# Masks on ScalarE and a new order of the step in a graph attention and expert kernel

## The chip, the cores and the metric

The kernel runs as one program on one core of a Trainium2 chip. The metric is the device time of one execution in microseconds, the median over several executions. The engines are TensorE (PE for its matmuls, PEld for its weight loads), VectorE (DVE), ScalarE (ACT), GpSimd (POOL) and SyncE (SP).

## The reference, cut to what matters

A block of a graph network over 6250 nodes of 256 values and 206250 edges sorted by destination: graph attention, linear attention with a feed-forward layer, and a mixture of 8 experts of which each node uses two.

```python
xn = layernorm(x)
# 1. graph attention: one score an edge, softmax over the edges of a destination
q = tanh(xn @ Wq + bq); k = xn @ Wk + bk               # 25 columns each
w = sum(q[s] * k[d], axis=1) / 5
ew = exp(w - segment_max(w, d)[d])
g = segment_sum((ew / segment_sum(ew, d)[d])[:, None] * xn[s], d)
# 2. linear attention over all nodes, then a feed-forward layer of 1024
kv, k_sum = einsum(phi(k), v), phi(k).sum()
x1 = layernorm(xn + (phi(q) @ kv) / (phi(q) @ k_sum) @ Wo + bo) * g1 + b1n
m = layernorm(x1 + relu(x1 @ W1 + b1) @ W2 + b2) * g2 + b2n
x = x + g + m
# 3. router over 8 experts, the best two with weights that sum to one
t = layernorm(x)
p = softmax(t @ router.T); combine = top2(p), normed
out = x + t + sum(combine[:, e] * (gelu(t @ w1[e] + eb1[e]) @ w2[e] + eb2[e]) for e in range(8))
```

## The kernel before

Nodes are cut into 49 blocks of 128. Each block has 36 tiles of 128 edges. GpSimd gathers one tile with one indirect DMA (line 606), 36 for a block, into one of two buffers; a group of gathers of block s waits until the aggregation of block s-2 has used the tiles that it replaces (`M["wu"]`).

After a startup (norms, node table, sums for the linear attention, the front of block 0 and its aggregation) the kernel runs a pipeline. Step s holds, on every engine, four kinds of work:

- **aggregation of block s**: `w0` to `w8` on ScalarE (lines 690 to 703: four tiles each, exp of a bias minus 2^100 times a mask) and `a0` to `a8` on TensorE (line 894); `mg`, `mh` on VectorE take out the sums (1310 to 1321), and ScalarE has a small `mg` between them (line 708);
- **dense part of block s-1**: `q`, `qphi`, `att`, `attT`, `o`, `x1T`, `f1a`, `f1b`, `f2a`, `f2b`, `xmT`, `lg`, `rt`, the hidden layers of four pairs of experts `h0` to `h3`, their second layers `y0` to `y3`, sums on VectorE `s0` to `s3`, and `cT`, `cb2` for the experts' second bias;
- **late part of block s-2**: `y2`, `y3`, `s2`, `s3` and the store;
- **front of block s+1**: `br` (segment breaks and local destinations), `e0` to `e5` (one-hot compares), `f0` to `f5` (masks), `k0` to `k5` (scores of six tiles each, TensorE then VectorE), `g1` to `g4` (segment maxima by scans on VectorE, with a small transpose on TensorE ahead of each).

The order of the work is written out by hand: the list `ORDER` (line 71) names the stages, and each engine goes through the same list and issues its own part of every stage that it has (`in_order`, line 373). Startup uses two other lists, `AHEAD` and `FIRST`. The last block's dense part runs with the same `ORDER` and nothing beside it.

VectorE's norms are single stages: `o` is the first norm with what follows it (1449 to 1459), `f2b` is the second and the third norm (1461 to 1469). Each norm ends in three Newton steps of two small instructions (1395, 1396). A mask is one VectorE instruction over six tiles of 128x128 (line 1242), which writes 1 where an edge's destination isn't the row's node.

Matmul results lie in eight banks. The hidden layers use `b_d[1]`, `b_d[2]`, `b_d[1]`, `b_d[2]` for the four pairs (line 1008), so that `h2` waits for the gelu of `h0` and `h3` for that of `h1`; `cT` and `cb2` write `b_d[1]` too. The bank `b_e` holds two sums of the startup and then nothing.

Of the kernel before, what the change touches and what calls it, by code (L numbers as in the profile page):

```python
# [10 lines left out]
BF16 = mybir.dt.bfloat16  # L11
# [3 lines left out]
ALU = mybir.AluOpType  # L15
# [48 lines left out]
ORDER = """e0 q qphi w0 y2 e1 w1 s2 att e2 y3 w2 s3 br a0 attT e3 k0 w3 a1 o e4 k1 w4 a2 k2 e5 w5 a3 k3 w6 a4 k4 x1T w7 a5 k5  # L64
           f1a g1 f1b w8 g2 f2a g3 f2b g4 a6 f0 a7 f1 a8 mg xmT f2 lg mh h0 rt f3 h1 h2 f4 y0 cT h3 f5 cb2 s0 y1 s1""".split()
# [47 lines left out]
def graph_block(nc, xpad, src_t, dst_t, dst_n, dst_w, dst_e, rowvec, kvvec, qkvec, colvec, wqk, wq, wkv, wo, w1, w2, rw, ew1, ew2, eb2, out):  # L113
    ctx = ExitStack()
    with ctx:
# [45 lines left out]
        dloc = sb("dst_local", [P, CH], BF16)  # L161
# [98 lines left out]
        b_c = b_d[1]  # L260
# [373 lines left out]
        def _(act):  # L634
# [55 lines left out]
            def weights(s, par, G, q, first=False):  # L690
                if q == 0:
                    act.wait_ge(G["eb"][0], at(G["eb"], s))
                    if G is V:
                        nc.scalar.activation(sm[:, par, 5:6], sm[:, par, 4:5], ACT.Exp).then_inc(G["es"][0], 1)

                if q >= RING:
                    act.wait_ge(G["wu"][0], at(G["wu"], s, q - RING + 1))
                elif not first:
                    act.wait_ge(G["wu"][0], at(G["wu"], s - 1, NP - RING + q + 1))
                for j in range(q * PT, (q + 1) * PT):  # L700
                    ins = nc.scalar.activation(wgt[:, j % (RING * PT), :], farm[:, j, :], ACT.Exp,  # L701
                                               bias=ebias[:, par, j:j + 1], scale=-BIG)
                ins.then_inc(G["w"][0], 1)

# [9 lines left out]
            def dense_parts(b):  # L714
# [26 lines left out]
                def gelu(p):  # L741
                    act.wait_ge(d_eh[0], at(d_eh, b, p + 1))
                    for e in range(2):
                        for m in range(2):
                            c = V_EB1 + (2 * p + e) * 2 + m
                            ins = nc.scalar.activation(hex_[p][:, e, m, :],  # L746
                                                       b_d[1 + p % 2][:, (2 * e + m) * P:(2 * e + m + 1) * P],
                                                       ACT.Gelu, bias=cv[:, c:c + 1])
# [27 lines left out]
        def _(pe):  # L776
# [155 lines left out]
            def dense_parts(b, par, h, merged, late):  # L932
# [6 lines left out]
                def p_q():  # L939
                    if b == 0:  # L940
                        pe.wait_ge(s_wload, 16 * 9)

                        pe.wait_ge(s_kvm, 1)
                    else:

                        pe.wait_ge(d_eu[0], at(d_eu, b - 1, 1))
                    pe.wait_ge(d_xl[par], h * 16 + 16)
                    for m in range(2):
                        for c in range(2):
                            ins = pe.matmul(b_d[1][:, m * P:(m + 1) * P], s_wq[:, c, m * P:(m + 1) * P], xl[:, par, c, :],  # L950
                                            start=(c == 0), stop=(c == 1))
                    ins.then_inc(d_q[0], 1)
# [48 lines left out]
                def hidden(p):  # L1001
                    if p >= 2:

                        pe.wait_ge(d_eg[0], at(d_eg, b, p - 1))
                    for e in range(2):
                        for m in range(2):
                            for c in range(2):
                                ins = pe.matmul(b_d[1 + p % 2][:, (2 * e + m) * P:(2 * e + m + 1) * P],  # L1008
                                                s_e1[:, 2 * p + e, c, m * P:(m + 1) * P], xt[:, c, :],
                                                start=(c == 0), stop=(c == 1))  # L1010
                    ins.then_inc(d_eh[0], 1)
# [50 lines left out]
        def _(dve):  # L1062
# [161 lines left out]
            def block_edges(s, place, seen, G):  # L1224
# [3 lines left out]
                if G is M:  # L1228
# [8 lines left out]
            def mask(g, G, replaced=None):  # L1237
                tiles = slice(g * GT, (g + 1) * GT)
                if replaced is not None:

                    dve.wait_ge(M["w"][0], at(M["w"], replaced, (g * GT + GT - 1) // PT + 1))
                v.tensor_tensor(farm[:, tiles, :], iota_b[:, :].unsqueeze(1).broadcast_to([P, GT, P]),  # L1242
                                dloc[:, tiles].unsqueeze(2).broadcast_to([P, GT, P]), ALU.not_equal).then_inc(G["far"][0], 1)
# [25 lines left out]
            def front(s, par, h):  # L1269
# [32 lines left out]
                parts.update({f"f{g}": (lambda g=g: mask(g, M, s - 1 if s else None)) for g in range(NG)})  # L1302
# [22 lines left out]
            def further(k, b, c):  # L1325
# [5 lines left out]
                for g in range(NG):  # L1331
                    mask(g, V)
                    compare(k, 0, 2, k, node_id[:, bass.ds(b, 1)], V, g)
# [47 lines left out]
            def layer_norm(tick, wait, link, src, k, mid=None, g=None):  # L1381
# [41 lines left out]
            def dense_parts(b, par, h):  # L1423
# [25 lines left out]
                def norm_1():  # L1449
                    dve.wait_ge(d_o[0], at(d_o, b))  # L1450
                    link(v.tensor_tensor(y1, b_d[1][:, 0:D], y1, ALU.add))
                    _, r = layer_norm(tick, wait, link, y1, 0, x1, rv[:, R_G1:R_G1 + D])
                    v.scalar_tensor_tensor(x1, x1, r, rv[:, R_B1:R_B1 + D], ALU.mult, ALU.add).then_inc(d_x1[0], 1)
                    dve.wait_ge(d_x1[0], at(d_x1, b))

# [5 lines left out]
                def norm_2_3():  # L1461
# [30 lines left out]
                def add_early(p):  # L1492
                    add_experts(b, p, link)
# [3 lines left out]
                def add_b2():  # L1497

# [4 lines left out]
                parts.update({"qphi": q_phi, "att": attention, "o": norm_1, "f2b": norm_2_3, "lg": logits,  # L1503
# [60 lines left out]
```

## Time and profile before

| what | value |
|---|---|
| median of 3 runs | 2997.9 us (2995.2 to 2997.9) |
| time of the profiled execution | 2993.4 us |
| its span | 2991.4 us |
| matmul busy | 2548.3 us, 85% |
| weight load busy | 2163.0 us, 72% |
| VectorE busy | 2047.0 us, 68% |
| GpSimd busy | 1740.8 us, 58% |
| ScalarE busy | 1239.9 us, 41% |
| mean granted clock of TensorE | 0.917 |

Read it in this order. The shares say which engine could be the bound; the stretches say whether all of the span looks alike, which it does from about 270 us to 2890 us: one pattern that repeats with every step. So a single step is read from the timeline, and what is found there counts 47 times. The clock column says in which stretch TensorE ran at 2.4 GHz (1.00) and in which partly at 1.2 GHz (towards 0.5).

### The profile page before, as it was taken

To read this page: it belongs to the slowest core of one execution; us is meant where nothing else is said; L and a number is where in the kernel's file an instruction comes from. 1 tells how busy PE (TensorE), PEld (TensorE's weight loads), DVE (VectorE), ACT (ScalarE), POOL (GpSimd) and SP (SyncE) were. 2 spreads that over 40 slices of the span, in tenths; PEclk is the share of its full clock that TensorE was granted. 3 is DMA by queue.
4 is the path that set the end of the run, shared out by engine and by line. 5 is a ranking of instruction groups with operands and counts; after the bars stand their busy time and mean duration, and the time that the engine had idled before them with its cause. 6 is when DMAs were issued, how large, how long until landed. Compare 5 with 4: busy or idle time off the path is not lost.

```text
span 2991.4 us, 44565 instructions
## 1 busy us (share of the span) xinstructions
PE 2548.3 (85%) x14755; PEld 2163.0 (72%) x14756; DVE 2047.0 (68%) x6252; ACT 1239.9 (41%) x3806; POOL 1740.8 (58%) x1782
## 2 busy tenths in 40 slices
PE   6588888888888888888888888888888888888897
PEld 6355777777777777777777777777777777777776
DVE  6445767767767767777777677677677677677664
ACT  4244344344344344343343443443443443443442
POOL 1573656656656656656656656656656656656600
PEclk6799999999999999999999999999999999999998
DMA  9763444444444444454444444444444444444500
GB/s 249 261 224 107 124 127 135 126 134 129 123 138 125 125 137 127 125 136 127 123 138 125 124 137 127 124 137 127 123 138 124 128 134 128 127 134 126 121 18 4
DMA packets 180690, 392.08 MB, mean 131 GB/s; under 512 B 57660, under 2 KB 116136, under 8 KB 173672
## 3 DMA queue, kind: packets, MB, share of 16 engines
q0 software_dynamic: 84880, 257.04, 31.9%
q1 hardware_dynamic: 87608, 117.31, 13.0%
q10 hardware_dynamic: 7968, 14.83, 1.7%
q8 instruction: 119, 1.95, 0.3%
q14 instruction: 115, 0.94, 0.1%
HBM read 367.65 MB, written 21.39 MB: 130 GB/s over the span
## 4 chain that ended last, share of the span: by engine, by line
PE 66%; DVE 27%; issue 3%; DMA 2%; ACT 1%; SPq 0%; DVEq 0%; ACTq 0%
PE bank_d L1008 15%; PE bank_agg L894 14%; PE bank_agg L915 6%; PE bank_d L988 6%; PE bank_d L981 6%; PE bank_d L915 6%; DVE ln_small L1395 4%; DVE far_mask L1242 3%; PE bank_d L838 3%; DVE ln_small L1396 2%; DVE ln_small L1384 2%; PE bank_scores L848 2%; DVE block_rows L1405 2%; PE bank_d L998 2%; PE bank_d L970 1%
## 5 line engine op out<-in xcount | busy, mean ns | idle before, releaser
L606 POOL DMA_INDIRECT gathered_rows<-node_table,src_idx x1764 | 1732.4, 982 | 1029.0 <-issue 547.1
L894 PE MATMUL bank_agg<-gathered_rows,weights 128*128 128x258 f32 x3528 | 891.9, 403 | 2.9 <-ACT weights L701 2.9
L894 PEld LDWEIGHTS bank_agg<-gathered_rows,weights 128*128 128x128 f32 x3528 | 677.2, 199 | 99.7 <-ACT weights L701 3.7
L701 ACT ACTIVATE weights<-far_mask,exp_bias 128x128 f32<-128x128 bf16 x1764 | 550.9, 391 | 135.7 <-PE bank_agg L894 135.7
L1008 PE MATMUL bank_d<-xn_t,w_expert 128*128 128x128 f32 x3136 | 471.0, 322 | 0.0
L1008 PEld LDWEIGHTS bank_d<-xn_t,w_expert 128*128 128x128 f32 x3136 | 460.7, 237 | 6.3
L1242 DVE TENSOR_TENSOR far_mask<-iota_b,dst_local 128x768 bf16<-128x768 bf16 x294 | 269.9, 956 | 3.5
L746 ACT ACTIVATE h_ff<-bank_d,col_vectors 128x128 f32<-128x128 f32 x588 | 168.0, 368 | 208.0 <-PE bank_d L1008 208.0
L708 ACT ACTIVATE softmax_cols<-softmax_cols 128x1 f32<-128x1 f32 x49 | 9.9, 203 | 568.2 <-DVE softmax_cols L1316 568.2
L848 PEld LDWEIGHTS bank_scores<-block_keys,onehot_t 128*128 128x128 bf16 x1764 | 101.1, 101 | 184.4 <-DVE onehot_t L1249 135.2
L848 PE MATMUL bank_scores<-block_keys,onehot_t 128*128 128x78 bf16 x1764 | 114.8, 203 | 125.0 <-DVE score_products L1259 117.5
L1500 DVE TENSOR_TENSOR block_rows<-bank_d,block_rows 128x256 f32<-128x256 f32 x49 | 20.8, 425 | 291.1 <-PE bank_d L1031 291.1
L717 ACT ACTIVATE xn_t<-bank_d 128x256 f32<-128x256 f32 x147 | 55.6, 378 | 340.5 <-PE bank_d L936 340.5
L988 PE MATMUL bank_d<-w_ff,h_ff 128*128 128x256 f32 x784 | 194.7, 391 | 0.0
L981 PE MATMUL bank_d<-xn_t,w_ff 128*128 128x128 f32 x1568 | 194.1, 279 | 0.5 <-ACT xn_t L717 0.5
L1263 DVE TENSOR_REDUCE scores<-score_products 128x6 f32<-128x450 f32 x294 | 182.8, 622 | 10.0
L981 PEld LDWEIGHTS bank_d<-xn_t,w_ff 128*128 128x128 f32 x1568 | 184.4, 193 | 1.3 <-ACT xn_t L717 0.9
L915 PE MATMUL bank_d<-w_expert,h_ff 128*128 128x256 f32 x784 | 185.3, 379 | 0.0
L1259 DVE TENSOR_TENSOR score_products<-bank_scores,gathered_rows 128x450 f32<-128x450 f32 x294 | 181.0, 616 | 0.0
L998 PE MATMUL bank_d<-w_router,xn_t 128*128 128x8 f32 x196 | 45.6, 343 | 156.2 <-ACT xn_t L717 156.2
L732 ACT ACTIVATE h_ff<-bank_d,col_vectors 128x128 f32<-128x128 f32 x392 | 112.1, 369 | 158.7 <-PE bank_d L981 158.7
L998 PEld LDWEIGHTS bank_d<-w_router,xn_t 128*128 128x128 f32 x196 | 41.0, 291 | 168.0 <-ACT xn_t L717 168.0
(230 smaller groups left out, 3371.3 us busy)
## 6 DMA issues: line engine op xcount, KB each, us to landing
onehot_t<-dst_row SPq DMA_DIRECT2D x49, 1152.0 KB, 6.2
gathered_rows<-node_table,src_idx POOLq DMA_INDIRECT x1764, 2.8
own_rows<-node_table SPq DMA_DIRECT2D x49, 128.5 KB
block_x<-xn_turned SPq DMA_DIRECT2D x49, 128.0 KB, 2.7
xn_t_loaded<-xn_turned SPq DMA_DIRECT2D x49, 128.0 KB, 2.3
block_x<-in_xpad SPq DMA_DIRECT2D x49, 128.0 KB, 2.6
block_x<-node_table SPq DMA_DIRECT2D x49, 128.0 KB, 3.4
out<-result SPq DMA_DIRECT2D x49, 128.0 KB
```

Source lines behind the costliest of these rows:

```text
L606: nc.gpsimd.indirect_dma_start(out=rows[:, par, j, :], out_offset=None, in_=table, in_offset=bass.IndirectOffsetOnAxis(ap=src_i[:, place, ...
L701: ins = nc.scalar.activation(wgt[:, j % (RING * PT), :], farm[:, j, :], ACT.Exp, bias=ebias[:, par, j:j + 1], scale=-BIG)
L746: ins = nc.scalar.activation(hex_[p][:, e, m, :], b_d[1 + p % 2][:, (2 * e + m) * P:(2 * e + m + 1) * P], ACT.Gelu, bias=cv[:, c:c + 1])
L848: ins = pe.matmul(b_s[g % 2][:, j * KEYS:(j + 1) * KEYS], onehot[:, par, g * GT + j, :], kcur[:, par, :], start=True, stop=True)
L894: ins = pe.matmul(b_a[:, 0:n], wgt[:, j % (RING * PT), :], rows[:, par, j, 0:n], start=(j == 0), stop=(j == CH - 1))
L915: ins = pe.matmul(b_y[p][:, e * D:(e + 1) * D], hex_[p][:, e, m, :], s_e2[:, 2 * p + e, m, :], start=(m == 0), stop=(m == 1))
L981: ins = pe.matmul(b_d[1 + half][:, m % 4 * P:(m % 4 + 1) * P], s_w1[:, c, m * P:(m + 1) * P], xt[:, c, :], start=(c == 0), stop=(c == 1))
L988: ins = pe.matmul(b_d[0][:, 0:D], hff[:, m, :], s_w2[:, m, :], start=(m == 0), stop=(m == FC - 1))
L1008: ins = pe.matmul(b_d[1 + p % 2][:, (2 * e + m) * P:(2 * e + m + 1) * P], s_e1[:, 2 * p + e, c, m * P:(m + 1) * P], xt[:, c, :], start=(c ...
L1242: v.tensor_tensor(farm[:, tiles, :], iota_b[:, :].unsqueeze(1).broadcast_to([P, GT, P]), dloc[:, tiles].unsqueeze(2).broadcast_to([P, GT, ...
L1259: v.tensor_tensor(prod, found[:, :, 0:3 * SM].rearrange("p t (a k) -> p t a k", a=3), rows[:, par, tiles, CQ:CQ + SM].unsqueeze(2).broadca ...
L1263: ins = v.tensor_reduce(score[:, tiles], pflat[:, :].rearrange("p (t k) -> p t k", t=GT), AX.X, ALU.add)
```

## The change

It has five parts.

- **Masks.** VectorE's mask instruction is gone. ScalarE writes the mask instead, as `Abs(column number - local destination)`, one activation of 128x128 for a tile, 36 for a block; the bias is `ndl`, the negated local destination, now in f32. The zero stays where the destination matches, and elsewhere the mask holds a distance instead of 1. The stages `f0` to `f5` are now ScalarE's. `weights` waits for them, and `br` on VectorE waits until the masks before have been written, since it rewrites `ndl`.
- **Order.** The list `ORDER` is new. `AHEAD` and `FIRST` are as before.
- **Finer stages on VectorE.** `o` keeps the first norm, and what followed it is `ob`; the second norm is `n2`, the third is `n3`, and the sum behind it is `nx`.
- **Banks.** The third pair's hidden layer, `cT` and `cb2` use `b_e`. So `h2` waits for nothing, `h3` waits for the gelu of `h1`, and `q` waits for the gelu of `h0` of the block before, not for its first sum.
- **Norms.** In the Newton steps `scalar_tensor_tensor(t, r, r, x)` stands for `tensor_scalar(t, r, r, x)`.

```diff
-ORDER = """e0 q qphi w0 y2 e1 w1 s2 att e2 y3 w2 s3 br a0 attT e3 k0 w3 a1 o e4 k1 w4 a2 k2 e5 w5 a3 k3 w6 a4 k4 x1T w7 a5 k5
-           f1a g1 f1b w8 g2 f2a g3 f2b g4 a6 f0 a7 f1 a8 mg xmT f2 lg mh h0 rt f3 h1 h2 f4 y0 cT h3 f5 cb2 s0 y1 s1""".split()
+ORDER = """q br w0 y2 s2 qphi e0 w1 y3 s3 e1 att a0 e2 e3 k0 e4 f0 w2 k1 a1 attT a2 o w3 k2 w4 w5 f1 a3 a4 x1T k3
+           w6 k4 f1a f1b e5 f2a f2 ob f2b n2 n3 a5 a6 a7 k5 f3 a8 w7 w8 xmT g1 lg mg h0 h1 h2 rt g2 mh f4 nx y0 cT
+           f5 g3 s0 h3 cb2 y1 s1 g4""".split()
...
-        dloc = sb("dst_local", [P, CH], BF16)
+        ndl = sb("dst_local_negated", [P, CH])
...
-        b_c = b_d[1]
+        b_h = [b_d[1], b_d[2], b_e, b_d[2]]
+        b_c = b_e
...
+                act.wait_ge(G["far"][0], at(G["far"], s, (q * PT + PT - 1) // GT + 1))
...
+            def mask(s, G, g):
+                if g == 0:
+                    act.wait_ge(G["loc"][0], at(G["loc"], s))
+                if G is M and s:
+
+                    act.wait_ge(G["w"][0], at(G["w"], s - 1, (g * GT + GT - 1) // PT + 1))
+                for j in range(g * GT, (g + 1) * GT):
+                    ins = nc.scalar.activation(farm[:, j, :], iota_b[:, :], ACT.Abs, bias=ndl[:, j:j + 1])
+                ins.then_inc(G["far"][0], 1)
...
-                        pe.wait_ge(d_eu[0], at(d_eu, b - 1, 1))
+                        pe.wait_ge(d_eg[0], at(d_eg, b - 1, 1))
...
-                    if p >= 2:
-
-                        pe.wait_ge(d_eg[0], at(d_eg, b, p - 1))
+                    if p == 3:
+
+                        pe.wait_ge(d_eg[0], at(d_eg, b, 2))
...
+                if G is M and s:
+
+                    dve.wait_ge(M["far"][0], at(M["far"], s - 1))
...
-                link(v.tensor_scalar(dloc[:, :], dst_i[:, place, :], at_block, None, ALU.subtract))
+                link(v.tensor_scalar(ndl[:, :], dst_i[:, place, :], at_block, -1.0, ALU.subtract, ALU.mult))
...
-                v.tensor_tensor(farm[:, tiles, :], iota_b[:, :].unsqueeze(1).broadcast_to([P, GT, P]),
-                                dloc[:, tiles].unsqueeze(2).broadcast_to([P, GT, P]), ALU.not_equal).then_inc(G["far"][0], 1)
...
-                    link(v.tensor_scalar(t, r, r, x, ALU.mult, ALU.mult))
+                    link(v.scalar_tensor_tensor(t, r, r, x, ALU.mult, ALU.mult))
...
-                parts.update({"qphi": q_phi, "att": attention, "o": norm_1, "f2b": norm_2_3, "lg": logits,
+                parts.update({"qphi": q_phi, "att": attention, "o": norm_1, "ob": beside_ff, "n2": norm_2, "n3": norm_3, "nx": add_normed, "lg": logits,
```

## Rows read from the trace of the kernel before

**Rows 1.** Stretches: length, busy (PE, PEld, DVE, ACT, POOL), clock, DMA share, GB/s.
```profile
1499.99:1555.44 55.45, 47.99 (x287) 41.27 (x287) 39.71 (x122) 23.36 (x74) 35.55 (x36) 0.94 0.46 128
2892.31:2937.03 44.72, 41.71 (x247) 36.94 (x246) 20.53 (x76) 23.36 (x74) 0.00 (x0) 1.00 0.05 16
...
1518.00:1521.00 3.00, 3.00 (x16) 2.38 (x15) 2.80 (x7) 1.19 (x5) 2.33 (x3) 0.59 0.37 98
...
1542.00:1545.00 3.00, 3.00 (x19) 3.00 (x18) 2.63 (x15) 1.50 (x3) 2.09 (x4) 0.61 0.42 112
```

**Rows 2.** Timeline of one step: start, length, engine, line, idle before and releaser.
```profile
1506.47 1.98 PE L894 MATMUL bank_agg<-gathered_rows,weights 128*128 128x258 f32 x8
...
1515.87 0.37 PE L848 MATMUL bank_scores<-block_keys,onehot_t 128*128 128x78 bf16 x6 [2.50 <-DVE score_products L1259]
...
1516.07 2.84 PE L894 MATMUL bank_agg<-gathered_rows,weights 128*128 128x258 f32 x8
...
1530.05 0.42 DVE L1463 TENSOR_TENSOR block_rows<-bank_d,block_rows 128x256 f32<-128x256 f32 x1 [0.75 <-PE bank_d L988]
...
1536.42 0.41 DVE L1467 TENSOR_SCALAR block_rows<-block_rows,ln_small 128x256 f32<-128x256 f32 x1
...
1536.89 0.44 PE L936 MATMUL bank_d<-ident_f,block_rows 128*128 128x128 f32 x2 [1.28 <-DVE block_rows L1467]
...
1537.79 1.83 DVE L1242 TENSOR_TENSOR far_mask<-iota_b,dst_local 128x768 bf16<-128x768 bf16 x2
...
1540.11 0.20 ACT L708 ACTIVATE softmax_cols<-softmax_cols 128x1 f32<-128x1 f32 x1 [11.89 <-DVE softmax_cols L1316]
...
1540.64 0.78 PE L998 MATMUL bank_d<-w_router,xn_t 128*128 128x8 f32 x4 [3.31 <-ACT xn_t L717]
...
1541.27 7.07 PE L1008 MATMUL bank_d<-xn_t,w_expert 128*128 128x128 f32 x48
...
1546.88 1.43 POOL L606 DMA_INDIRECT gathered_rows<-node_table,src_idx  x1 [0.30 <-issue]
1548.62 0.95 POOL L606 DMA_INDIRECT gathered_rows<-node_table,src_idx  x1 [0.30 <-issue]
...
1554.62 1.00 DVE L1405 SCALAR_TENSOR_TENSOR block_rows<-bank_agg,router,block_rows 128x256 f32<-128x256 f32 x2 [0.53 <-PE bank_agg L915]
...
1555.77 1.97 PE L915 MATMUL bank_agg<-w_expert,block_rows 128*128 128x256 f32 x8 [0.36 <-DVE block_rows L1405]
```

**Rows 3.** Timeline of the last step, without a front, and of the last dense part.
```profile
2894.38 3.60 ACT L701 ACTIVATE weights<-far_mask,exp_bias 128x128 f32<-128x128 bf16 x12
...
2923.52 0.44 PE L936 MATMUL bank_d<-ident_f,block_rows 128*128 128x128 f32 x2 [1.66 <-DVE block_rows L1467]
2924.94 0.61 PE L998 MATMUL bank_d<-w_router,xn_t 128*128 128x8 f32 x4 [0.98 <-ACT xn_t L717]
2925.41 5.60 PE L1008 MATMUL bank_d<-xn_t,w_expert 128*128 128x128 f32 x48
...
2950.90 5.33 PE L981 MATMUL bank_d<-xn_t,w_ff 128*128 128x128 f32 x32 [0.47 <-ACT xn_t L717]
```

**Rows 4.** Groups by line: count, busy us, mean ns of one, idle before.
```profile
L1242 DVE TENSOR_TENSOR far_mask<-iota_b,dst_local 128x768 bf16<-128x768 bf16 x294 | 269.9, 956 | 3.5
...
L1263 DVE TENSOR_REDUCE scores<-score_products 128x6 f32<-128x450 f32 x294 | 182.8, 622 | 10.0
...
L1259 DVE TENSOR_TENSOR score_products<-bank_scores,gathered_rows 128x450 f32<-128x450 f32 x294 | 181.0, 616 | 0.0
...
L1395 DVE TENSOR_SCALAR ln_small<-ln_small 128x1 f32<-128x1 f32 x441 | 120.3, 273 | 16.2
...
L746 ACT ACT_TABLE_LOAD x49 | 62.9, 1283 | 0.9
...
L1396 DVE SCALAR_TENSOR_TENSOR ln_small<-ln_small 128x1 f32<-128x1 f32 x441 | 70.1, 159 | 15.1
```

**Rows 5.** Waits, GpSimd: total us, times, longest.
```profile
POOL gathered_rows L606 <- issue: 547.1, 1717, 24.4
```

More of the change, by code:

```diff
@@ L703, in weights, with front_parts @@
                 ins.then_inc(G["w"][0], 1)
+            def mask(s, G, g):
[6 more added lines that the diff above has]
+                ins.then_inc(G["far"][0], 1)
+            def front_parts(f):
+                return {f"f{g}": (lambda g=g: mask(f, M, g)) for g in range(NG)}
             def weight_parts(s, par, first):
@@ L746, in gelu @@
                             ins = nc.scalar.activation(hex_[p][:, e, m, :],
[L747 removed]
+                                                       b_h[p][:, (2 * e + m) * P:(2 * e + m + 1) * P],
                                                        ACT.Gelu, bias=cv[:, c:c + 1])
@@ L762, in further @@
             def further(k, b, c):
+                for g in range(NG):
+                    mask(k, V, g)
                 for q in range(NP):
@@ L767, in step @@
                 in_order(weight_parts(s, par, not dense), dense_parts(s - 1) if dense else {},
-                         {} if dense else kv_steps(kv_step), order=order)
+                         front_parts(s + 1) if after else {}, {} if dense else kv_steps(kv_step), order=order)
             further_chunks(act, further, lambda b: act.nop())
-            pipeline(lambda s, par, h: in_order(kv_steps(kv_step), order=AHEAD), step,
+            pipeline(lambda s, par, h: in_order(front_parts(s), kv_steps(kv_step), order=AHEAD), step,
                      lambda b, par, h: in_order(dense_parts(b)))
@@ L1007, in hidden @@
                             for c in range(2):
-                                ins = pe.matmul(b_d[1 + p % 2][:, (2 * e + m) * P:(2 * e + m + 1) * P],
+                                ins = pe.matmul(b_h[p][:, (2 * e + m) * P:(2 * e + m + 1) * P],
                                                 s_e1[:, 2 * p + e, c, m * P:(m + 1) * P], xt[:, c, :],
@@ L1301, in front @@
                 parts.update({f"e{g}": (lambda g=g: compare(s, par, par, h, node_id[:, s:s + 1], M, g)) for g in range(NG)})
-                parts.update({f"f{g}": (lambda g=g: mask(g, M, s - 1 if s else None)) for g in range(NG)})
                 parts.update({"br": lambda: block_edges(s, par, h * M["edges"] + M["edges"], M), "g1": tile_scans, "g2": row_scans,
@@ L1331, in further @@
                 for g in range(NG):
-                    mask(g, V)
                     compare(k, 0, 2, k, node_id[:, bass.ds(b, 1)], V, g)
@@ L1449, in norm_1 @@
                 def norm_1():
+                    wait()
                     dve.wait_ge(d_o[0], at(d_o, b))
@@ L1453, in norm_1, with beside_ff @@
                     v.scalar_tensor_tensor(x1, x1, r, rv[:, R_B1:R_B1 + D], ALU.mult, ALU.add).then_inc(d_x1[0], 1)
+                def beside_ff():
                     dve.wait_ge(d_x1[0], at(d_x1, b))
@@ L1459, in norm_1, with norm_2 @@
                     tick(v.tensor_tensor(xr, xr, rv[:, R_B2:R_B2 + D], ALU.add))
-                def norm_2_3():
+                def norm_2():
+                    wait()
                     dve.wait_ge(d_f2[0], at(d_f2, b))
@@ L1465, in norm_2_3, with norm_3, add_normed @@
                     link(v.scalar_tensor_tensor(xr, x1, r, xr, ALU.mult, ALU.add))
+                def norm_3():
+                    wait()
                     mean, r = layer_norm(tick, wait, link, xr, 2)
                     v.tensor_scalar(xm, xr, mean, r, ALU.subtract, ALU.mult).then_inc(d_xm[0], 1)
+                def add_normed():
                     dve.wait_ge(d_xm[0], at(d_xm, b))
@@ L1492, in add_early @@
                 def add_early(p):
+                    wait()
                     add_experts(b, p, link)
@@ L1497, in add_b2 @@
                 def add_b2():
+                    wait()
                     dve.wait_ge(d_cb2[0], at(d_cb2, b))
```

4 lines of the change are left out of this document (removed).

## The prediction

> **What bounds the kernel now.** I read the shares of busy time first, then the slices (all alike from about 270 us on), then the stretches of one step, then that step's timeline, and last the groups by line. A step lasts 55.45 us, and in it matmuls are busy for 47.99 us, VectorE for 39.71, GpSimd for 35.55 and ScalarE for 23.36 [rows 1]. So no engine is full, and TensorE is the nearest. The question is what its idle time waits for, and the timeline gives it as three holes [rows 2]:
>
> - 2.50 us at 1515.87, ahead of `k3`. The releaser is VectorE's product of an earlier score group: VectorE is behind, because the first norm, what follows it, and the compares stand in its queue ahead of the scores.
> - 1.28 us at 1536.89, ahead of `xmT`. TensorE has done `a6` to `a8` and waits for the third norm.
> - 3.31 us at 1540.64, ahead of the logits. It is named as a wait for ScalarE's copy of the transposed rows, but that copy is late because ScalarE sat for 11.89 us on `mg`, which stands before `xmT` in the list; `mg` in turn waited on VectorE, which wrote two masks first (1.83 us from 1537.79).
>
> A smaller one of 0.36 us lies ahead of `y2`, for the sum `s1`.
>
> Behind the long holes the granted clock is partly at its lower level: 0.59 in the 3 us from 1518, 0.61 in the 3 us from 1542 [rows 1]. The price can be read: the 48 matmuls of `h0` to `h2` took 7.07 us there and 5.60 us in the last step, where the holes ahead of them were 1.66 and 0.98 us and the clock stayed at 1.00 [rows 1 to 3]; four tiles of aggregation took 2.84 us against 1.98 [rows 2]. So holes of 2.5 us and of 1.28 with 3.31 us were followed by the low clock, and 1.66 with 0.98 us were not.
>
> **What TensorE needs in a step.** The last step has no front and ran at clock 1.00; its matmuls were busy for 41.71 us [rows 1]. A front adds six score groups, each 0.20 us from start to next start (1515.87 to 1516.07) [rows 2], 1.2 us, and four small transposes and their switches, for which I take 0.6 to 1.5 us: 43.5 to 44.4. From the other side: 47.99 less the excess at the low clock, 7.07 - 5.60 = 1.47, and 2.84 - 1.98 = 0.86 with about as much again for the three small stages and the tiles behind it, so 1.7: 44.8. I take 44.7. The step of 55.45 is then 44.7 of work, 7.5 of idle time and 3.2 of low clock.
>
> **Masks.** VectorE loses 6 instructions of 0.956 us a step [rows 4], 5.7 us. ScalarE gains 36 activations of 128x128. No activation of this shape with this function is in the trace; the exp of a tile from the same bf16 buffer, with a bias per partition, runs at 3.60 / 12 = 0.30 us a tile [rows 3], so 10.8 us, and 23.36 becomes 34.2 us. The bounds are 0.27 (a little better than any row) and 0.39 (each as long as an isolated one), 9.7 to 14 us. In a step of 46 us ScalarE is then at 74%, and it matters where the masks stand. The tight place is `f2`, `f3`, `w7`: behind the second relu of `f1b` ScalarE has 12 masks (3.6 us) and one group of weights (1.2), ready some 6.1 us after `f1b` ended (1.2 of relu included), while TensorE has `f2a`, `f2b`, `a5`, `a6` of about 1.75 each, 7.0. Cover 0.9 us; at 0.39 a mask the cover is gone by about 0.2 us. `f4` lies ahead of the copy for `cb2`, covered by `g2`, `y0` and `h3`, and `f5` ahead of the last gelu, whose result is only wanted in the next step. The waits that `weights` and `mask` gain are on ScalarE's own earlier work and fall due long after it; queued behind them are only its own weights. `br` on VectorE waits for `f5` of the step before, several us old. These are costed at nothing on that ground. In the startup the masks join the short loop that TensorE, VectorE and ScalarE go round together, six of them twice: 0 to 6 us, I take 3.
>
> **Hole at `k3`.** `k0` and `k1` now go before the first norm, and TensorE fetches `x1T` ahead of `k3`. The first norm starts when `o` is done and lasts about 3.7 us (the same instructions as `n2`, which with `n3` spans 1530.05 to 1536.83, 6.78 us [rows 2]); TensorE has `k2`, `a3`, `a4` meanwhile, 3.7 us. The hole goes to 0 to 0.3 us. What is late next is the copy of the transposed x1: with nothing beside it TensorE waits 0.47 us for such a copy [rows 3], and `k3`, `k4` of 0.2 each stand in the gap: 0.2 us.
>
> **Hole at `xmT`.** The cover of `n2` and `n3` grows from three aggregation stages to four and `k5`, 4 x 1.75 + 0.2 = 7.2 us, against 6.78 less the Newton saving: 0.4 us to spare. The Newton step goes from 273 ns towards the 159 of its neighbour [rows 4], which has one pointer operand less; I take 230, bounds 159 and 280. That is 9 x 0.043 = 0.4 us a step, 0.25 of it in `n2` and `n3`.
>
> **Hole at the logits.** `xmT` now precedes `mg` on ScalarE. But `g1` stands between `xmT` and `lg` on TensorE, and waits for `k5`'s scores on VectorE, which come behind `n3`: 0.62 + 0.62 and a small reduction [rows 4], 1.4 us after the third norm, that is 8.0 us after `f2b`, when TensorE is at 7.5. I charge 0.5 us. The scans then run beside `h0` to `h2`, the router behind them; `y0` needs nothing of the router, and `cT` comes 5 us after it.
>
> **Turn of the step.** `s1`, 1.00 us behind `y1` [rows 2], is covered by `g4` and `q`, so the 0.36 shrinks to 0.2. `att` waits for `qphi`, which stands behind `s2` on VectorE: 1.0 + 0.6 us against `y3` at 1.75: 0.2 us with the delays. SyncE's loads for two steps on now wait for `g4` at the very end of the step; the indices are wanted only after `a1`, 8 us later, and four issues and their landing take about half of that.
>
> **The free bank** takes `h2`'s wait for the first gelu away. At full clock that wait cost nothing seen, since the gelus kept pace; it counts in the last dense part, which has nothing beside it.
>
> **GpSimd.** A gather takes 0.95 us, and the gap between two is (547.1 - 24.4) / 1716 = 0.305 [rows 2, 5], so 36 take 45.2 us. Beside the masks some took up to 1.43 [rows 2], and the step's 35.55 us of busy time with its gaps is 46.5 us. This is the floor that comes next: 45.2 to 46.5, at 45.5 if most of the excess goes with VectorE's masks. The Trainium skill (GPSIMD Engine Reference, Specifications) states that its SBUF interface is contended by VectorE instructions with two SBUF inputs; the 1.43 beside such a mask agrees, and by that rule the lower value holds.
>
> **Sum.** 44.7 + 0.2 (`x1T`) + 0.5 (`g1`) + 0.2 + 0.2 (turn) + 0.6 for joints too small to single out = 46.4 us a step, with the clock at 1.00 since no hole comes near 1.66. 47 steps x (55.45 - 46.4 = 9.05) = 425 us. The last step loses most of its 1.66 and 0.98: 2 us. The last dense part gains 0.5, the startup costs 3. The profiled execution had 2993.4 us: 2993.4 - 425 - 2 - 0.5 + 3 = 2568.9. The median before lies 4.5 above that execution, so 2570 for the median is within 0.2%.
>
> **Rivals.**
>
> - One hole stays, with its clock. The likeliest is `xmT`, with only 0.4 us to spare, or `a7` behind two groups of masks. If such a hole passes about 2 us it brings some 1.5 us of low clock: +2.5 to +4 us a step, 49 to 50.4, 2690 to 2755. For it: order lists of three engines seldom mesh as summed. Against it: each such place has cover in the sum. 15%.
> - GpSimd sets the pace. If the joints cost nothing, 45.2 to 45.6 a step, 2512 to 2531; if its gathers stay at 46.5, about 2575. 13% for under 2540.
> - The new function needs its own table. Then each of five runs of masks between other functions (`f0`; `f1`; `f2` with `f3`; `f4`; `f5`) costs two loads of 1.283 us [rows 4], 12.8 us a step on ScalarE. It decides against the change where fewer than 12.8 - 9.05 = 3.8 us of it are covered; with all uncovered the step is 59.2 us, and the kernel 2569 + 47 x 12.8 = 3171 us, slower. For it: the trace has no `Abs`. Against it: relu and copies run on both sides of the two loads a step without any more. 3%. The Trainium skill (ScalarE: Activation LUTs, What ACT_TABLE_LOAD costs) puts a switch at about 2.66 us with a drain; by that it would be 26.6 us a step, and 3819.
> - The change doesn't do what it says: TensorE's clock doesn't rise with the holes gone. Then 3.2 us a step stay: 49.6, 2720. 3%.
>
> Forecast 66%, 2540 to 2640. Measurement of this kernel tells 0.2% from no change. Faster 0.95, same 0.01, slower 0.04, the slower cases being the table and a wait that I don't see.
>
> **What would show it.** Right: steps of 46 to 47 us, clock near 1.00 in them, no hole over 0.6 us, VectorE at about 33.5 us and ScalarE at 34 a step, still two table loads a step, and GpSimd with almost no wait for the aggregation. Wrong: a hole ahead of `xmT` or `a7` (masks too slow), more table loads, or gathers above 1.3 us apart, which would put the bound on GpSimd.

## The result, and the profile after

| | before | changed |
|---|---|---|
| median, us | 2997.9 (2995.18 to 2999.64, 4 runs) | 2513.61 (2513.11 to 2514.96, 4 runs) |
| profiled execution (span), us | 2993.4 (2991.4) | 2513.15 (2511.3) |

The ratio is 0.8386, interval 0.8371 to 0.8400: 16% faster. The forecast of 2570 had the direction and most of the size, but it is 56 us too high, and the time lies below the low end of its range, 2540.

The page of the changed kernel, its busy times and slices:

```profile
PE 2388.7 (95%) x14755; PEld 2021.9 (81%) x14756; DVE 1749.6 (70%) x5958; ACT 1733.3 (69%) x5570; POOL 1701.5 (68%) x1782
...
PEclk9999999999999999999999999999999999999998
```

One step of the changed kernel as a stretch, from one start of `cb2` to the next, and a long stretch. The columns are those of [rows 1], to which it answers:

```profile
1500.06:1545.58 45.52, 44.80 (x288) 38.60 (x287) 33.58 (x116) 33.42 (x111) 34.55 (x37) 1.00 0.55 159
...
300.00:2450.00 2150.00, 2114.43 (x13528) 1822.30 (x13527) 1573.48 (x5416) 1569.20 (x5117) 1576.48 (x1644) 1.00 0.54 153
```

Matmuls are busy for 44.80 of 45.52 us, against 47.99 of 55.45 before, and from 300 us on the clock is at its upper level, 2.4 GHz, throughout. VectorE fell from 39.71 to 33.58 us, and ScalarE rose from 23.36 to 33.42. Here are the waits of the changed kernel on which the later text rests (us in total, times, longest):

```profile
POOL gathered_rows L608 <- issue: 561.9, 1762, 24.1
ACT xn_t L733 <- PE bank_d L954: 378.9, 147, 9.7
DVE block_rows L1477 <- PE bank_d L1006: 129.2, 49, 8.6
...
PE bank_max L882 <- DVE scores L1276: 24.1, 47, 0.6
```

The other engines now wait for TensorE, and TensorE has one wait of over 0.1 us a step, 0.51 us ahead of `g1` (24.1 us in 47 times). The timeline of that place, which answers to the holes of [rows 2]:

```profile
1527.39 0.42 DVE L1477 TENSOR_TENSOR block_rows<-bank_d,block_rows 128x256 f32<-128x256 f32 x1 [2.42 <-PE bank_d L1006]
...
1533.52 0.41 DVE L1484 TENSOR_SCALAR block_rows<-block_rows,ln_small 128x256 f32<-128x256 f32 x1
...
1534.36 0.38 PE L954 MATMUL bank_d<-ident_f,block_rows 128*128 128x128 f32 x2
...
1534.59 0.62 DVE L1276 TENSOR_REDUCE scores<-score_products 128x6 f32<-128x450 f32 x1
...
1534.78 0.38 ACT L733 ACTIVATE xn_t<-bank_d 128x256 f32<-128x256 f32 x1 [3.96 <-PE bank_d L954]
...
1535.26 0.28 PE L882 MATMUL bank_max<-ident_f,scores 128*36 128x128 f32 x1 [0.52 <-DVE scores L1276]
...
1535.38 0.51 PE L1016 MATMUL bank_d<-w_router,xn_t 128*128 128x8 f32 x4
...
1535.75 3.82 PE L1026 MATMUL bank_d<-xn_t,w_expert 128*128 128x128 f32 x32
```

The third norm ends at 1533.93 and `xmT` starts at 1534.36 with no wait: the 1.28 us are gone. ScalarE copies at once, and the logits follow `g1` with no wait of their own: of 3.31 us, 0.52 are left. That remainder waits for `k5`'s scores.

**Where the 480 us came from.** The exp of `qphi` runs once a block, so its first and last start give the mean step. That one line for the kernel before, then for the changed kernel:

```profile
L727 ACT ACTIVATE q_min<-q_min x49: 416/416/418, 273.1 to 2938.8; 128x256 f32<-128x256 f32 x49
```

```profile
L743 ACT ACTIVATE q_min<-q_min x49: 416/416/417, 274.9 to 2458.9; 128x256 f32<-128x256 f32 x49
```

The interval of the last step is 44.7 us before and 43.6 after. The other 47 take 2621.0 us before, 55.77 each, and 2140.4 after, 45.54 each: 480.6 us saved. The last step gives 1.1 more, the startup takes 1.8 more, the tail changes by 0.2. All of it is in the repeating step.

### The profile page after: what moved, and what is told of

Same layout as the page of the kernel before. It is cut to its first block, busy times and chain, and to the rows that moved or that the text cites. A ratio compares the mean times of both kernels' runs of the same rounds, so it can differ in the third digit from the quotient of the medians.

```text
span 2511.3 us, 46715 instructions
## 1 busy us (share of the span) xinstructions
PE 2388.7 (95%) x14755; PEld 2021.9 (81%) x14756; DVE 1749.6 (70%) x5958; ACT 1733.3 (69%) x5570; POOL 1701.5 (68%) x1782
## 4 chain that ended last, share of the span: by engine, by line
PE 78%; DVE 16%; issue 3%; DMA 2%; ACT 1%; SPq 0%; DVEq 0%; ACTq 0%
PE bank_agg L912 18%; PE bank_d L1026 11%; PE bank_agg L933 8%; PE bank_d L999 7%; PE bank_d L1006 7%; PE bank_d L933 6%; PE bank_extra L1026 3%; PE bank_d L856 3%; DVE ln_small L1406 3%; PE bank_scores L866 2%; PE bank_d L968 2%; DVE ln_small L1407 2%; PE bank_d L988 2%; DVE ln_small L1395 2%; PE bank_d L975 1%
## 5 line engine op out<-in xcount | busy, mean ns | idle before, releaser
L608 POOL DMA_INDIRECT gathered_rows<-node_table,src_idx x1764 | 1693.1, 960 | 607.5 <-issue 561.9
L912 PE MATMUL bank_agg<-gathered_rows,weights 128*128 128x258 f32 x3528 | 830.4, 385 | 2.9 <-ACT weights L704 2.9
L715 ACT ACTIVATE far_mask<-iota_b,dst_local_negated 128x128 bf16<-128x128 bf16 x1764 | 540.1, 395 | 23.2 <-DVE dst_local_negated L1255 18.6
L1026 PE MATMUL bank_d<-xn_t,w_expert 128*128 128x128 f32 x2352 | 288.7, 280 | 0.0
L1026 PEld LDWEIGHTS bank_d<-xn_t,w_expert 128*128 128x128 f32 x2352 | 271.6, 193 | 1.2
L1416 DVE SCALAR_TENSOR_TENSOR block_rows<-bank_agg,router,block_rows 128x256 f32<-128x256 f32 x196 | 94.9, 484 | 107.5 <-PE bank_agg L933 104.0
L933 PEld LDWEIGHTS bank_d<-w_expert,h_ff 128*128 128x128 f32 x784 | 144.9, 190 | 21.1
L1006 PEld LDWEIGHTS bank_d<-w_ff,h_ff 128*128 128x128 f32 x784 | 145.2, 190 | 17.7
L1262 DVE TENSOR_SCALAR onehot_t<-onehot_t,node_id 128x768 bf16<-128x768 int16 x294 | 134.1, 471 | 11.0 <-DMA onehot_t<-dst_row 6.0
L866 PEld LDWEIGHTS bank_scores<-block_keys,onehot_t 128*128 128x128 bf16 x1764 | 90.1, 98 | 42.9 <-issue 13.8
L856 PE MATMUL bank_d<-block_rows,block_x 128*128 128x512 f32 x196 | 99.7, 634 | 22.7 <-DMA block_x<-xn_turned 22.6
```

The costliest lines, as they stand in the source:

```text
L608: nc.gpsimd.indirect_dma_start(out=rows[:, par, j, :], out_offset=None, in_=table, in_offset=bass.IndirectOffsetOnAxis(ap=src_i[:, place, ...
L715: ins = nc.scalar.activation(farm[:, j, :], iota_b[:, :], ACT.Abs, bias=ndl[:, j:j + 1])
L856: ins = pe.matmul(kv_ps[i % 2][:, :], kv_xt[i % 4][:, c * P:(c + 1) * P], s_wkv[:, c, :], start=(c == 0), stop=(c == 1))
L912: ins = pe.matmul(b_a[:, 0:n], wgt[:, j % (RING * PT), :], rows[:, par, j, 0:n], start=(j == 0), stop=(j == CH - 1))
L933: ins = pe.matmul(b_y[p][:, e * D:(e + 1) * D], hex_[p][:, e, m, :], s_e2[:, 2 * p + e, m, :], start=(m == 0), stop=(m == 1))
L1006: ins = pe.matmul(b_d[0][:, 0:D], hff[:, m, :], s_w2[:, m, :], start=(m == 0), stop=(m == FC - 1))
```

## The experiments

The kernel before, run beside these, took 2990 to 2997 us, and five executions of one kernel below spread over 8 us. The startup alone varies: the first `qphi` began between 270 and 276 us in the changed kernel and the kernels that differ from it by the order. So single times compare to some 4 us only, and differences below that are read from "a step", the mean interval of 47 worked out as above, which two executions of the changed kernel give as 45.54 and 45.53.

### Which engine sets the pace now

A gather takes 0.960 us and the next comes 0.305 later; 36 of them make 45.5 us, just what a step takes. So GpSimd might be the bound, as one rival had it, although TensorE is the one that is full. Two kernels tell this apart.

`e2_fewer_gathers`: the last score group of each step gathers 4 tiles instead of 6 from the third block on (the other two keep old rows; VectorE's wait for the landings, not shown, is lowered to match).

```diff
-for j in range(g * GT, (g + 1) * GT):
+for j in range(g * GT, (g + 1) * GT - (2 if free is not None and g == NG - 1 else 0)):
```

> The changed kernel with two of the 36 gathers of each block left out from the third block on (those tiles hold rows of an earlier block, so the output is not the reference's): 2.5 us less of GpSimd work a step. Theory G (GpSimd paces): the step falls by 0.5 us or more, as far as TensorE's 44.8 us of work, to 44.8 to 45.0 us, 2480 to 2490 us. Theory P (TensorE paces): the step stays at 45.5 us and GpSimd now waits about 2 us a step for the aggregation, 2510 to 2516 us.

`e1_half_hidden`: the experts' first layer contracts over half of its rows, so TensorE has less to do (the result is no longer the reference's).

```diff
-for c in range(2):
+for c in range(1):
```

> The changed kernel with half of the experts' first layer left out (one of the two halves of the contraction, so the output is not the reference's): about 3.7 us less of TensorE work a step. Theory G, the gathers of GpSimd set the pace of the changed kernel at 45.5 us a step: no change, 45.1 to 45.5 us a step from the first step on, 2495 to 2514 us. Theory P, TensorE's own queue sets it (44.8 us of work and 0.7 us of holes) and the gathers merely keep up: the step falls at once to 42 to 43 us while the gathers' lead of some 22 us is used up at 2.5 to 3 us a step, for 7 to 9 steps; after that GpSimd holds it at 45.1 to 45.5. 2470 to 2495 us in all, and TensorE shows holes of 2 to 3 us a step in the later steps.

Measured: 2512.03 us with fewer gathers, steps of 45.52 as in the changed kernel, as the theory of TensorE's pace has it. The time that GpSimd gained went into a wait (41.1 us of it in the startup, the rest 2.8 us a step, as long as two gathers with their gaps):

```profile
POOL gathered_rows L608 <- PE bank_agg L912: 169.0, 47, 41.1
```

So TensorE sets the pace, and the agreement of 45.5 with 45.5 is a near tie. The second kernel shows what lies behind it: 2487.99 us, inside that theory's range too. Its first nine steps took 43.6 us in the mean, the later 38 took 44 to 48, mean 45.6; VectorE came to wait for rows that had not landed. Its stretches early and in the middle, then that wait:

```profile
300.00:600.00 300.00, 286.39 (x1761) 241.71 (x1762) 230.87 (x790) 230.59 (x762) 227.79 (x238) 1.00 0.56 161
1500.00:2000.00 500.00, 469.57 (x2795) 397.09 (x2794) 365.52 (x1263) 363.50 (x1196) 379.66 (x396) 0.97 0.55 158
```

```profile
DVE start_scores L1271 <- DMA gathered_rows<-node_table,src_idx: 155.4, 40, 5.7
```

TensorE work taken away pays only while the lead of the gathers lasts. After that GpSimd holds the step at 45.6 us there, which is no less than TensorE's 45.5 in the changed kernel. Its own cycle isn't one number, since the mean gather differs from kernel to kernel: see the masks and the last experiments.

### What the order is worth

`e4_old_order`: masks on ScalarE, banks and Newton form as changed, but the old list, with the new names put in where their work stood (`o ob`, `f2b n2 n3 nx`).

> The changed kernel with the stages in the order of before (the finer stages at the places of the coarse ones), the masks on ScalarE where they stood. If the relief of VectorE by 5.7 us was what mattered: the hole at k3 falls from 2.5 to about 2, that of the logits shrinks since mg comes 1.8 us sooner, but ScalarE now has f0 and f1 (3.6 us) ahead of mg and xmT: 53 to 55 us a step, 2880 to 2975 us. If the masks on ScalarE at the old places collide with the copy of the transposed rows: f2 stands between xmT and lg, so mh and the router come 1.8 us later, 55 to 57 us, 2975 to 3070 us.

Measured: 2859.11 us, 52.8 a step. TensorE's waits:

```profile
PE bank_scores L864 <- DVE score_products L1270: 109.4, 47, 2.3
PE bank_d L1014 <- ACT xn_t L731: 76.3, 49, 1.6
PE bank_d L952 <- DVE block_rows L1482: 59.8, 49, 6.7
```

These are the three holes of [rows 2], each shorter: 2.3 at `k3`, 1.6 at the logits, 1.1 at `xmT`. The time is 21 us below the lower of the two ranges expected. So all parts but the order give 138 us, and the order, added last, the other 346. How much is one swap? `e11_before_xmT_first` changes only the list of the kernel before:

```diff
-a7 f1 a8 mg xmT f2 lg mh
+a7 f1 a8 xmT f2 lg mg mh
```

> The kernel of before with one thing changed: xmT, f2 and lg stand ahead of mg in its order. TensorE's hole of 3.31 us ahead of the logits shrinks to 0.5. Theory R, the hole simply goes: 55.8 - 2.8 - 1.5 of low clock = 51.5 us a step, 2795 us. Theory N, the next thing is as late: VectorE has three masks (2.8 us) ahead of the maximum of the logits, so router exp, mg, table load and the gelu of h0 come late, and h2, which needs that gelu's bank, waits 1.5 to 2.5 us: 53.5 to 55 us a step, 2885 to 2955 us.

Measured: 2830.01 us, 166 less than before, 52.1 a step. That lies between the two theories, and inside neither. Its waits:

```profile
PE bank_scores L847 <- DVE score_products L1258: 117.6, 47, 2.5
PE bank_d L935 <- DVE block_rows L1466: 70.5, 49, 6.9
PE bank_d L1007 <- ACT h_ff L745: 58.3, 35, 1.8
...
PE bank_d L997 <- ACT xn_t L716: 23.2, 49, 0.5
```

The hole at the logits went from 3.31 to 0.5 us, and part of it (58.3 us over the kernel) came back as a wait of `h2` for the gelu of its bank. The holes at `k3` and `xmT` did not move. The saving of 3.6 us a step is more than the hole's 2.8 less what came back: the clock's mean rose too, and matmuls were busy for less time. The stretches from 300 us on, of the kernel before and then of this one:

```profile
300.00:2937.03 2637.03, 2286.34 (x13574) 1972.41 (x13573) 1860.25 (x5700) 1106.60 (x3456) 1611.71 (x1642) 0.93 0.45 125
```

```profile
300.00:2300.00 2000.00, 1772.83 (x11024) 1515.32 (x11022) 1523.06 (x4650) 894.40 (x2792) 1374.44 (x1383) 0.98 0.49 138
```

By these shares of busy time, a step of 55.8 us had 48.3 of matmuls and 7.5 of idle time, and one of 52.1 has 46.2 and 5.9. So about 1.6 us of the saving are idle time and 2.1 are matmuls that ran faster. The moves that closed the holes at `k3` and `xmT` were not undone one by one.

`e8_mg_first` puts the old fault into the changed kernel:

```diff
-w7 w8 xmT g1 lg mg
+w7 w8 mg xmT g1 lg
```

> The changed kernel with mg ahead of xmT in the list, as it was before. The copy of the transposed rows then waits for VectorE's mg, which follows k5: TensorE's hole ahead of the logits grows from 0.5 to some 1.7 us. If a hole of that size leaves the clock at its upper level: 46.6 to 46.9 us a step, 2560 to 2580 us. If it brings the lower level with it (1.5 us a step): 48 to 48.5 us, 2630 to 2655 us.

Measured: 2554.88 us, 46.5 a step, 0.9 more than the changed kernel and a little under the lower range expected. In its timeline the hole ahead of `g1` stays and a second follows ahead of the logits:

```profile
1511.24 0.29 PE L880 MATMUL bank_max<-ident_f,scores 128*36 128x128 f32 x1 [0.50 <-DVE scores L1274]
1512.20 0.61 PE L1014 MATMUL bank_d<-w_router,xn_t 128*128 128x8 f32 x4 [0.67 <-ACT xn_t L731]
```

The same fault costs a quarter of the 3.6 us that its removal gave in the kernel before, and its 1.2 us of holes left the clock at its upper level (1.00 from 300 to 2350 us). The parts are not additive: the worth of a swap depends on what else is late.

### Masks: what they cost on VectorE

`e3_masks_on_dve`: new order, but the masks are VectorE's old instruction again.

```diff
-ins = nc.scalar.activation(farm[:, j, :], iota_b[:, :], ACT.Abs, bias=ndl[:, j:j + 1])
+v.tensor_tensor(farm[:, tiles, :], iota_b[...], dloc[...], ALU.not_equal)
```

> The changed kernel with the masks back on VectorE, at the places that the new order gives them: VectorE is at 33.7 + 5.7 = 39.4 us a step again, ScalarE back at 23.4. If the new order is what brought the gain: VectorE has room, and only f3, which then lies between k5's scores and the scans ahead of the logits, adds about 1 us: 46.5 to 47 us a step, 2560 to 2585 us. If the relief of VectorE was needed: f1 behind k2 and f2 ahead of ob, and f3, put each a hole of 1 to 2 us with low clock behind it: 49 to 52 us a step, 2680 to 2820 us.

`e5_masks_dve_fewer_gathers`: the same, with the gathers cut as in `e2_fewer_gathers`.

> The kernel with the masks on VectorE in the new order, and in it two of 36 gathers of each block left out from the third block on (so the output is not the reference's). In the run with the masks on VectorE the steps were 45.5 us for the first eight and then 47 on average, while a gather beside a mask took 1.27 us on average and 0.96 elsewhere. Theory S, what the masks cost there is GpSimd's rate alone: 34 x (1.02 + 0.30) = 44.9 us fits, every step is 45.5 to 45.7 us, 2510 to 2522 us. Theory V, VectorE's own 5.7 us a step cost something as well: the later steps stay above 46.3 us, 2550 to 2600 us.

Measured: 2599.29 and 2515.44 us. The first lies between the two ranges expected for it, the second in that of theory S. With the masks alone the first seven steps took 45.4 to 45.6 us, the later forty 45.5 to 51.5 (mean 47.7); with fewer gathers besides, every step but the first (46.0) took 45.5 to 45.6, though VectorE was busy for 38.4 us of each. So VectorE has the time for its masks. What they cost, 86 us, goes by way of the gathers. The gathers' group in the changed kernel, and then with masks on VectorE:

```profile
L608 POOL DMA_INDIRECT gathered_rows<-node_table,src_idx x1764 | 1693.1, 960 | 607.5 <-issue 561.9
```

```profile
L608 POOL DMA_INDIRECT gathered_rows<-node_table,src_idx x1764 | 1797.1, 1019 | 603.6 <-issue 555.5
```

The extra 59 ns x 36 = 2.1 us a step put GpSimd's cycle at (1.019 + 0.305) x 36 = 47.7, which is what the later steps took. The timeline of that kernel shows the place:

```profile
1203.02 0.95 POOL L608 DMA_INDIRECT gathered_rows<-node_table,src_idx  x1 [0.30 <-issue]
1204.27 3.02 POOL L608 DMA_INDIRECT gathered_rows<-node_table,src_idx  x1 [0.30 <-issue]
1204.32 0.94 DVE L1244 TENSOR_TENSOR far_mask<-iota_b,dst_local 128x768 bf16<-128x768 bf16 x1
1205.53 0.94 DVE L1244 TENSOR_TENSOR far_mask<-iota_b,dst_local 128x768 bf16<-128x768 bf16 x1
```

A gather that starts beside two masks took 3.02 us. All 98 gathers of over 1.2 us in that trace overlap a mask. The mean is 1.06 us for the 316 that overlap one, 2.78 for the 44 that overlap two, and 0.955 elsewhere. The Trainium skill (GPSIMD Engine Reference, Specifications) states contention of GpSimd's SBUF interface with VectorE instructions that have two SBUF inputs; these rows agree.

### The small parts

`e6_newton_undone`:

```diff
-link(v.scalar_tensor_tensor(t, r, r, x, ALU.mult, ALU.mult))
+link(v.tensor_scalar(t, r, r, x, ALU.mult, ALU.mult))
```

> The changed kernel with the Newton steps as before. Measured for the new form: 220 ns against 273. The third norm ends 6 x 0.053 = 0.3 us later, so xmT, which has 0.2 us to spare, comes 0.1 later, and k5's scores, g1 and the logits 0.3 later: 45.8 us a step, 2525 to 2530 us. If nothing on that chain counts: 45.5 and 2512 to 2516 us.

`e7_banks_undone`: `b_h`, `b_c` and their waits (not shown) as before, and `s0` behind `cb2` again.

```diff
-        b_h = [b_d[1], b_d[2], b_e, b_d[2]]
-        b_c = b_e
+        b_h = [b_d[1], b_d[2], b_d[1], b_d[2]]
+        b_c = b_d[1]
```

> The changed kernel with the banks as before: h2 in the bank of h0, cT and cb2 in it too, and s0 set behind cb2 in the order, which that needs. In the changed kernel the gelu of h0 begins at 1538.51, behind router exp, mg and a table load, and ends 1.1 us later, while h2 starts at 1539.3: so a hole of 0.3 to 0.5 us ahead of h2, and h3, cb2 and q follow without one. 45.8 to 46.1 us a step, 2525 to 2542 us. The prediction's claim that this wait costs nothing would give 45.5 and 2512 to 2516 us.

Measured: 2531.98 and 2530.72 us, 46.0 and 45.9 a step, so each part is worth 0.4 to 0.5 us a step. That is 2 us above the range expected for the first and inside it for the second. The waits with the Newton form undone, then that form's group in the changed kernel:

```profile
PE bank_max L882 <- DVE scores L1276: 39.0, 47, 0.9
...
PE bank_d L954 <- DVE block_rows L1465: 13.8, 49, 3.9
```

```profile
L1406 DVE SCALAR_TENSOR_TENSOR ln_small<-ln_small 128x1 f32<-128x1 f32 x441 | 96.8, 220 | 15.7
```

The new form takes 220 ns against 273 [rows 4], and the six instructions on the way to `g1` make 0.32 us, which the hole there shows (0.83 against 0.51); the other three lengthen the way to `x1T`, where the wait went from 0.04 to some 0.2 ((13.8 - 3.9) / 48). Of the banks' 0.40 us a hole of 0.14 ahead of `h2` is seen; busy time of matmuls rose by the rest, 44.80 to 45.06. Which of the two edits in that kernel costs it, the banks with their waits or the place of `s0`, was not separated.

### Towards a better version

The one hole left is `g1`, which waits for `k5`. The copy of `xmT` needs cover, and `k5` could be it. `e9_k5_in_gap` moves it there with the logits ahead of `g1`; `e10_k5_in_gap_fewer_gathers` is that with the gathers cut; `e12_g1_late` moves `g1` behind `h0` too; `e14_g1_late_fewer_gathers` is that with the gathers cut; `e13_changed_again` is the changed kernel, timed beside `e12` and `e14`.

```diff
-a5 a6 a7 k5 f3 a8 w7 w8 xmT g1 lg mg h0 h1
+a5 a6 a7 f3 a8 w7 w8 xmT k5 lg g1 mg h0 h1
```

```diff
-a5 a6 a7 k5 f3 a8 w7 w8 xmT g1 lg mg h0 h1
+a5 a6 a7 f3 a8 w7 w8 xmT k5 lg mg h0 g1 h1
```

> The changed kernel with k5 set behind xmT and g1 behind lg: TensorE's part of k5 (0.2 us) and not a wait for VectorE's scores fills the gap in which ScalarE copies the transposed rows, so the logits come some 0.3 us sooner. If GpSimd's cadence is no limit yet: 45.2 us a step, 2498 to 2502 us. If it is (36 gathers at 0.95 + 0.305 us are 45.2 us, and with the few that VectorE's compares stretch 45.3 to 45.5): the step falls only while the gathers' lead lasts, 2503 to 2513 us.

> The same order with two of 36 gathers of each block left out from the third block on (so the output is not the reference's). With GpSimd out of the way the step shows what the order itself allows: 45.2 us, 2496 to 2500 us. If this differs from the run with all gathers by less than 2 us, GpSimd is no limit there.

> The order of the last trial with g1 now behind h0: there TensorE stood 0.59 us ahead of g1 for k5's scores, here 1.9 us of matmuls lie in that place. What is left on TensorE's path is 0.26 us ahead of lg: 44.9 + 0.4 = 45.3 us a step, 0.2 less than in the changed kernel, 2502 to 2506 us, if GpSimd allows it. With the gathers at 45.5 a step (0.959 + 0.305 us each) the gain lasts no longer than their lead: 21.7 us at 0.2 a step outlast the 47 steps, so the lead shrinks by some 10 us and the time is the same 2502 to 2506. If VectorE's scans, which now come behind h0, delay g2 or rt: 45.5 us or more, 2513 us.

> The changed kernel as it is, on the chip of its neighbours in this call: 45.54 us a step, 2511 to 2516 us. It is what the other order is compared with.

> The order with g1 behind h0 and two of 36 gathers of each block left out from the third block on (so the output is not the reference's). If GpSimd is no limit in 47 steps, the step is that of the run with all gathers within 0.05 us; if it already is one there, the step here is lower by 0.1 to 0.3 us.

| kernel | us (runs) | ratio to before, interval | a step |
|---|---|---|---|
| e9_k5_in_gap | 2532.92 (4) | 0.8454, 0.8440 to 0.8468 | 45.95 |
| e10_k5_in_gap_fewer_gathers | 2530.85 (1) | | 45.95 |
| e13_changed_again | 2512.29 (5) | 0.8384, 0.8372 to 0.8397 | 45.53 |
| e12_g1_late | 2498.87 (5) | 0.8350, 0.8336 to 0.8364 | 45.28 |
| e14_g1_late_fewer_gathers | 2502.41 (1) | | 45.29 |

The first move made it slower by 0.4 us a step, where a gain was expected, with all gathers and with fewer. TensorE's waits with `k5` in the gap, then with `g1` late:

```profile
PE bank_max L880 <- DVE scores L1274: 27.5, 47, 0.6
...
PE bank_d L1014 <- ACT xn_t L731: 13.3, 49, 0.5
```

```profile
PE bank_d L1014 <- ACT xn_t L731: 13.3, 49, 0.5
```

`g1` follows `k5` on VectorE by 1.4 us wherever `k5` stands, and with only the logits between them the hole came along; a second of 0.26 us stands ahead of the logits. With `h0` between, the hole at `g1` is gone and the 0.26 is what is left: 45.28 us a step. This version beats both kernels, by 0.5% over the changed one (2498.87 / 2512.29 = 0.9947; its runs took 2496.7 to 2504.5 us, the others 2509.0 to 2514.3). The step is what was expected, the time 3 us less. Cutting its gathers left the step as it was, so TensorE paces it too, and again by a hair: all 36 gathers of a step take (0.954 + 0.305) x 36 = 45.3 us there. Their group:

```profile
L606 POOL DMA_INDIRECT gathered_rows<-node_table,src_idx x1764 | 1683.0, 954 | 602.3 <-issue 549.9 <-PE bank_agg L910 52.4
```

## Why the prediction was right and wrong

- **TensorE's work, 44.7 us: right**, 44.80 measured. Of its two ways to that figure the step less its low-clock excess was the good one (44.8). The last step plus a front gave 43.5 to 44.4, which is too low.
- **Clock 1.00 once the holes are short: right.** The rival with no clock gain (2720) fell.
- **The three long holes go: right.** `k3` has none, `xmT` none, the logits none behind `g1`. `n2` to the end of `n3` takes 6.54 us, against 6.78 in [rows 2].
- **`g1`, 0.5 us: right**, 0.51 measured.
- **The other joints: wrong, and this is the step that failed.** The sum charged 0.2 for the copy of `x1T`, 0.2 for `y2`, 0.2 for `att`, and 0.6 "for joints too small to single out". The mean idle times of TensorE ahead of them in a step of the changed kernel were 0.04, 0.03, 0.09 and 0.06: 0.2 in place of 1.2, so 0.7 for all joints in place of 1.7. Small waits of the timeline were carried over at half their size although the new list puts enough of TensorE's work into them (`k3` and `k4` behind `x1T`, `g4` and `q` ahead of `y2`), and an allowance with no row was put on top. The step came to 45.52, not 46.4: 47 x 0.88 = 41 us of the error. The groups over the 40 steps from 500 to 2321 us, each with its idle time behind the second bar:

```profile
L866 PE MATMUL bank_scores<-block_keys,onehot_t 128*128 128x78 bf16 x1440 | 83.3, 198 | 2.5
L933 PE MATMUL bank_agg<-w_expert,block_rows 128*128 128x256 f32 x320 | 78.6, 388 | 1.1 <-DVE block_rows L1416 0.4
L954 PE MATMUL bank_d<-ident_f,block_rows 128*128 128x128 f32 x160 | 32.8, 286 | 1.6
L975 PE MATMUL bank_d<-kv_blocks,q_min 128*128 128x132 f32 x160 | 28.7, 302 | 3.8 <-DVE q_min L1441 0.4
```

- **The step of before: mis-sized.** 55.45 was read from one step and multiplied by 47. The steps repeat in threes, 55.0, 55.45 and 56.8 us, mean 55.77: 47 x 0.32 = 15 us. The two make 56 us, the error; what the smaller terms missed nearly cancels.
- **Startup 3, last step 2, last part 0.5 us:** 1.8, 1.1 and 0.2 measured, too little to matter. The 1.8 can't be told from no change: the startups of two executions of the changed kernel differ by 1.6.
- **Masks hidden on ScalarE, 0.30 us a tile, no table load of their own: right.** The timeline of the changed kernel shows twelve in one run, and the loads, two a step as before:

```profile
1524.88 3.61 ACT L715 ACTIVATE far_mask<-iota_b,dst_local_negated 128x128 bf16<-128x128 bf16 x12
...
1536.99 0.20 ACT L724 ACTIVATE softmax_cols<-softmax_cols 128x1 f32<-128x1 f32 x1
...
1537.21 1.28 ACT L762 ACT_TABLE_LOAD   x1
...
1538.51 2.24 ACT L762 ACTIVATE h_ff<-bank_d,col_vectors 128x128 f32<-128x128 f32 x8
```

- The load starts 0.02 us behind one activation, and the next starts 0.02 us behind the load. The Trainium skill (ScalarE: Activation LUTs, What ACT_TABLE_LOAD costs) gives 1.28 us for the load, which this row matches, and a drain of 1.38 us on top, for which these rows leave no room on either side.
- **Newton 230 ns:** 220 measured; the hole at `g1` would be 0.83 without it.
- **The bank's wait "cost nothing seen": wrong.** The free bank with `s0`'s place is worth 0.4 us a step.
- **GpSimd's floor of 45.2 to 46.5 us, and almost no wait for the aggregation: right** (45.5 in the changed kernel, 45.3 to 45.7 in those with the same gathers and masks), and the masks' part in it can be larger than the 1.43 us gather of [rows 2] let one see. Moving the masks was argued as VectorE time and hidden cost; what they give in the new order, 86 us, they give through the gathers. As a rival, "GpSimd sets the pace" had the right time, 2512 to 2531, for the wrong reason: TensorE paces.
- **The range: wrong at its low end.** The rival with 13% began at 2512, its condition being that the joints cost nothing; the range stopped at 2540. The joints' lower bound, taken at 0.5 for `g1` alone, gives 45.2 us a step and about 2513, and belonged inside. That this is the measured time is luck, as the step before and the step after were then both 0.3 too short.

## What to carry to other kernels

Where an order list meshes, price a joint only if a wait of its own is computed for it, and let the lower bound of the step be the work of the fullest engine plus those waits alone. Take the length of a loop step from its first and last start over all passes, not from one pass. When two engines end within 1% of each other, cut the work of one to learn which paces, and look at late steps as well as early ones, since a lead hides the slower one for a while.

## What the runs showed of the hardware

- The issue of an indirect gather took 0.955 us in the mean beside no mask instruction of VectorE, 1.06 when it overlapped one (two SBUF inputs, 0.94 us long), and 2.78 when it overlapped two. That cost 86 us of the kernel's time, though VectorE had time to spare (38.4 us busy of 45.5 with fewer gathers).
- The mean gather differed with the order of the other engines' work alone: 0.954 us in `e12_g1_late`, 0.960 in the changed kernel, 0.963 in `e8_mg_first`. With the gaps that is 45.3, 45.5 and 45.6 us for 36. No run tells why.
- Holes of 0.50 and 0.67 us within a microsecond left TensorE's clock at its upper level in every step (1.00 in `e8_mg_first`), as 1.66 and 0.98 did in [rows 3].
- A 128x1 instruction of VectorE with one pointer operand and two tensors took 220 ns where one tensor and two pointers took 273.
- With low-clock phases in it, the step of the kernel before varied in threes by 1.8 us; with the clock at its upper level throughout, 44 of the 47 steps of the changed kernel agreed within 0.1 us.
